# A graph transformer layer on one core: the join of run ends with early loads, an early forward scan, a narrower exponential and merges in alternating order

**Profiler page.** The page is one execution under the profiler, slowest core; times in us unless marked ns, Lnnn a source line. Parts: engine busy times, 40 slices in busy tenths (PEclk is TensorE's granted clock), DMA queues, the critical chain, the costliest instruction groups (busy, mean ns, idle before and its releaser), DMA issues. The chain is left out here.

```text
span 1920.7 us, 38901 instructions
## 1 busy us (share of the span) xinstructions
PE 1457.2 (76%) x10431; PEld 1310.6 (68%) x10432; DVE 1378.3 (72%) x3042; ACT 658.5 (34%) x1444; POOL 839.1 (44%) x889
## 2 busy tenths in 40 slices
PE   4765999997566666666666558699889888988885
PEld 2444888895455655555555436699888888888884
DVE  6896788866676777676767475877777777777763
ACT  0354333325355565555556245200011111111112
POOL 2000000000777777777777201000077777777771
PEclk9855899998678787877787669799999999999997
DMA  3222555541445454445443010144344444444441
GB/s 97 82 85 103 168 168 170 162 149 45 129 126 131 133 131 131 132 130 132 130 128 99 10 59 1 39 138 138 98 125 122 123 113 118 120 117 119 115 114 46
DMA packets 197283, 215.12 MB, mean 112 GB/s; under 512 B 36516, under 2 KB 176790, under 8 KB 197174
## 3 DMA queue, kind: packets, MB, share of 16 engines
q1 hardware_dynamic: 163734, 130.79, 23.2%
q0 software_dynamic: 33440, 82.96, 16.1%
HBM read 175.31 MB, written 38.32 MB: 111 GB/s over the span
## 5 line engine op out<-in xcount | busy, mean ns | idle before, releaser
L788 POOL DMA_INDIRECT gath<-h_rows,idx_stage x385 | 374.2, 972 | 332.3 <-DMA h_rows<-h 215.2
L773 POOL DMA_INDIRECT gath<-qv_rows,idx_stage x220 | 214.2, 974 | 427.8 <-DMA qv_rows<-qkv 361.1
L2332 PE MATMUL ps<-h,scratch 128*128 128x128 f32 x2750 | 321.6, 277 | 4.3 <-DVE scratch L1699 3.9
L2332 PEld LDWEIGHTS ps<-h,scratch 128*128 128x128 f32 x2750 | 316.6, 194 | 5.4 <-DVE scratch L1699 4.8
L1699 DVE TENSOR_TENSOR scratch<-score,ps 128x3200 f32<-128x3200 f32 x55 | 191.7, 3487 | 78.6 <-PE ps L2347 75.4
L773 POOL DMA_INDIRECT scratch<-qv_rows,idx_stage x220 | 212.9, 968 | 67.0 <-issue 64.9
L1828 ACT ACTIVATE qkv<-ps 128x800 uint16 x152 | 127.2, 837 | 229.3 <-PE ps L2154 229.2
L1928 ACT ACTIVATE gath<-gath 128x512 f32<-128x512 f32 x110 | 69.0, 630 | 396.5 <-DVE gath L1723 396.4
L2209 PE MATMUL ps<-qkv,hT 128*128 x880 | 158.9, 340 | 24.9 <-DVE hT L1394 18.0
L2347 PE MATMUL ps<-onehot,gath 128*128 128x128 f32 x880 | 122.7, 288 | 62.3 <-DVE onehot L915 40.8
L2209 PEld LDWEIGHTS ps<-qkv,hT 128*128 128x128 f32 x880 | 149.7, 254 | 29.2 <-issue 28.9
(11 more groups left out here) (329 smaller groups left out, 2251.5 us busy)
## 6 DMA issues: line engine op xcount, KB each, us to landing
gath<-sums_rows SPq DMA_DIRECT2D x200, 200.0 KB, 2.9
sums_rows<-qkv SPq DMA_DIRECT2D x152, 200.0 KB, 1.9
gath<-in_edge_attr SPq DMA_DIRECT2D x440, 64.0 KB
score<-dst_rows SPq DMA_DIRECT2D x110, 128.0 KB
gath<-h_rows,idx_stage POOLq DMA_INDIRECT x385
gath<-qv_rows,idx_stage POOLq DMA_INDIRECT x220
scratch<-qv_rows,idx_stage POOLq DMA_INDIRECT x220
score<-edge_src SPq DMA_DIRECT2D x55, 64.0 KB, 3.0
```

Source lines behind the costliest of these rows:

```text
L773: pool.indirect_dma_start(of_group(j)[:, u, :], None, qv_rows[:, :], bass.IndirectOffsetOnAxis(ap=idx_stage[:, j // RING, i:i + 1], axis=0 ...
L788: pool.indirect_dma_start(gath[:, i, 0:width], None, table[:, :], bass.IndirectOffsetOnAxis(ap=idx_stage[:, j // RING, i:i + 1], axis=0)). ...
L2332: i = pe.matmul(ps[:, B7:B7 + D], sel_home[home][:, b * P:(b + 1) * P], h[:, b, :], start=b == 0, stop=b == NW - 1)
```

**Timings so far.**

| what | value |
|---|---|
| time, median of three runs | 1918.67 us |
| the profiled execution: its own time, its span | 1922.28 us, 1920.7 us |
| busy share of the span: TensorE, VectorE, ScalarE, GpSimd | 76%, 72%, 34%, 44% |
| last add of the groups on VectorE (L1439) | starts 1071.14 us, 0.31 us |
| turns of the maxima on TensorE (L2256) | start 1072.97 us, 3.19 us for 16 passes |
| maxima plus penalties on VectorE (L1508) | start 1076.27 us |
| exponential on ScalarE (L1895), 8 x 880 | starts 1082.55 us, 0.94 us |
| maximum and sum products of the parts (L1525, L1526) | start 1088.56 and 1088.69 us, 0.22 us each |
| first instruction of the node factors (L1549) | starts 1108.99 us |
| copies of the groups' end rows (L1861, ScalarE), the last five | start 1055.93, 1058.74, 1062.98, 1065.79, 1068.59 us |
| DRAM stores of end rows (L675), the last two | issued 1066.52, 1069.33 us |
| loads of one block of end rows from DRAM (L659) | two issues of about 0.8 us each; 2.3 us to landing |

**Reference program.**

```python
h = jnp.maximum(_layernorm(x), 0.0)
q, k, v = ((h @ W).reshape(n, 8, 16) for W in (Wq, Wk, Wv))
scores = einsum('ehd,ehd->eh', q[row], k[col]) / sqrt(16)
smax = segment_max(scores, col, num_segments=n)
exp = jnp.exp(scores - smax[col])
ssum = segment_sum(exp, col, num_segments=n)
alpha = exp / (ssum[col] + 1e-08)
out = segment_sum(v[row] * alpha[..., None], col, num_segments=n)
attn = out.reshape(n, 128) @ Wo + bo
# then norm, a feed-forward layer, norm, and two more graph layers
```

**Change tried.** The store of end rows and the arithmetic of each step of the join stay. What differs:

- Blocks 0 to 6 of the end rows are loaded within three of the last seven groups (three, three and one block) in place of seven. Eight small loads of `pen_now` are added where the keys are loaded.
- TensorE turns blocks 0 to 6 without a wait for block 7, which goes to a bank of its own. VectorE scans forward over the first 840 ends, then over the last 40 with the carried maximum.
- The backward scan runs over ends 480 to 879, then 0 to 479; TensorE turns back each half as it comes. Only the joined maximum is turned back (8 columns a block).
- The difference and the exponential are formed after the turn, in 120 lanes x 64.
- Offsets of the merges are loaded in four lots of eight (two per half of the merges), the first before the parts are ready; merges alternate between the first and the second half of the list, and an add waits for the add before the last.

```diff
-        end_max, end_scan = (late_rows(PADDED)[0:HEADS, :] for _ in range(2))
-        end_both = late_rows(PADDED)[0:40, :]
-        end_all, end_factor = end_both[0:HEADS, :], end_both[32:32 + HEADS, :]
+        end_max, end_scan, end_all = (late_rows(PADDED)[0:HEADS, :] for _ in range(3))
...
+        small_parts = hT_wide[0:2 * BS, LINE - STEPS2 - NPB * HEADS:LINE - STEPS2]
+        assert at_[0] <= SUMS_AT and ROWS_AT + 3 * NS + 1 <= LINE - STEPS2 - NPB * HEADS
         onehot2 = gath[:, 0:16, :].rearrange("p s c -> p (s c)")
+        rows_max = gath[0:2 * BS, 16, 0:NPB * HEADS].rearrange("p (b e) -> p b e", e=HEADS)
+        EARLY_ENDS, HALF_ENDS = (NPB - 1) * 2 * BS, 4 * 2 * BS
+        HALF_MERGES, MERGE_LOAD = STEPS2 // 2, STEPS2 // 4
...
-        key_now, key_next, is_end = (sb(n_, [P, NPB]) for n_ in ("key_now", "key_next", "is_end"))
+        key_now, key_next, is_end, pen_now = (sb(n_, [P, NPB]) for n_ in ("key_now", "key_next", "is_end", "pen_now"))
...
+        def merge_order():
+
+            for part in range(2):
+                yield part, [(2 * (part * MERGE_LOAD + i) + half, part * MERGE_LOAD + i + half * HALF_MERGES, half * MERGE_LOAD + i)
+                             for i in range(MERGE_LOAD) for half in range(2)]
+
+        def load_merges(eng, merge_regs, which, part):
+
+            for half in range(2):
+                at = half * HALF_MERGES + part * MERGE_LOAD
+                eng.load(merge_regs[half * MERGE_LOAD:(half + 1) * MERGE_LOAD], merge_rows[0:1, which, at:at + MERGE_LOAD])
+
...
+                sp.dma_start(pen_now[0:wide, b:b + 1], end_pens[b * wide:(b + 1) * wide].rearrange("(p a) -> p a", a=1)).then_inc(sem("keys_in"), 16)
...
 
             def ends_stored(groups):
...
-                if not front and j < NPB - 1:
+                if not front and j < len(ENDS_LOADED_AT):
                     if j == 0:
                         sp.wait_ge(sem("a_onehotT"), NG)
                         sp.wait_ge(sem("ends_cleared"), 1)
-                    ends_stored((j + 1) * BS // U)
-                    load_ends(j, "ends_loaded")
-            assert NPB - 1 <= LATE_ADD and (NPB - 1) * BS <= (NG - 5) * U
+                    for b in ENDS_LOADED_AT[j]:
+                        ends_stored((b + 1) * BS // U)
+                        load_ends(b, "ends_loaded")
+            assert (NPB - 1) * BS == (NG - LATE_ADD + len(ENDS_LOADED_AT) - 1) * U
...
 
-            wide = 2 * BS
-            step(v.memset(end_both, 0.0))
+            wide, ends2 = 2 * BS, 2 * NS
+            step(v.memset(end_all[:, ends2:PADDED], 0.0))
+
+            def maxima(b0, b1, at):
+                step(v.tensor_tensor(end_max[:, b0:b1], ps[0:HEADS, at:at + b1 - b0], row_pens[:, b0:b1], ALU.add))
+
+            def forward(b0, b1):
+                step(v.tensor_tensor_scan(end_scan[:, b0:b1], row_break[:, b0:b1], end_max[:, b0:b1], NONE, ALU.add, ALU.max))
+
+            def backward(b0, b1):
+                v.tensor_tensor_scan(end_all[:, b0:b1][:, ::-1], row_break[:, b0 + 1:b1 + 1][:, ::-1], end_scan[:, b0:b1][:, ::-1],
+                                     NONE, ALU.add, ALU.max).then_inc(sem("x_less"), 1)
+
+            def carry(to, past, at):
+                step(v.scalar_tensor_tensor(to, past, row_break[:, at:at + 1], to, ALU.add, ALU.max))
+
+            v.wait_ge(sem("ends_turned"), 1)
+            maxima(0, HALF_ENDS, 0)
+            maxima(HALF_ENDS, EARLY_ENDS, BANK)
             settle()
-            v.wait_ge(sem("ends_turned"), 1)
-            for b0 in range(0, 2 * NS, 4 * wide):
-                n_ = min(4 * wide, 2 * NS - b0)
-                at = b0 // (4 * wide) * BANK
-                step(v.tensor_tensor(end_max[:, b0:b0 + n_], ps[0:HEADS, at:at + n_], row_pens[:, b0:b0 + n_], ALU.add))
+            forward(0, EARLY_ENDS)
+            v.wait_ge(sem("ends_turned"), 2)
+            maxima(EARLY_ENDS, ends2, B7)
             settle()
-            step(v.tensor_tensor_scan(end_scan[:, 0:2 * NS], row_break[:, 0:2 * NS], end_max[:, 0:2 * NS], NONE, ALU.add, ALU.max))
+            carry(end_max[:, EARLY_ENDS:EARLY_ENDS + 1], end_scan[:, EARLY_ENDS - 1:EARLY_ENDS], EARLY_ENDS)
             settle()
-            step(v.tensor_tensor_scan(end_all[:, 0:2 * NS][:, ::-1], row_break[:, 1:2 * NS + 1][:, ::-1], end_scan[:, 0:2 * NS][:, ::-1], NONE, ALU.add, ALU.max))
+            forward(EARLY_ENDS, ends2)
             settle()
-            v.tensor_tensor(end_factor[:, 0:2 * NS], end_max[:, 0:2 * NS], end_all[:, 0:2 * NS], ALU.subtract).then_inc(sem("x_less"), 1)
-
-            small = small_parts.rearrange("p (b q e) -> p b q e", q=2, e=HEADS)
+            backward(HALF_ENDS, ends2)
+            v.wait_ge(sem("x_less"), NBLK + 1)
+            carry(end_scan[:, HALF_ENDS - 1:HALF_ENDS], end_all[:, HALF_ENDS:HALF_ENDS + 1], HALF_ENDS)
+            settle()
+            backward(0, HALF_ENDS)
+            v.wait_ge(sem("ends_loaded"), (NPB - 1) * 32)
+            v.wait_ge(sem("last_loaded"), 32)
+            step(v.tensor_tensor(rows_max, raw_ends[:, :, 0:HEADS], pen_now[0:wide, :].unsqueeze(2).to_broadcast([wide, NPB, HEADS]), ALU.add))
+            settle()
+
+            merge_regs = [v.alloc_register(f"merge{i}") for i in range(HALF_MERGES)]
+            load_merges(v, merge_regs, 1, 0)
+            small = small_parts.rearrange("p (b e) -> p b e", e=HEADS)
+            turned = ps[0:wide, 2 * BANK:2 * BANK + NPB * HEADS].rearrange("p (b e) -> p b e", e=HEADS)
             v.wait_ge(sem("turned_back"), NBLK + 1)
-            step(v.tensor_copy(small_parts, ps[0:wide, 2 * BANK:2 * BANK + NPB * 2 * HEADS]))
-            settle()
+            v.tensor_tensor(small, rows_max, turned, ALU.subtract).then_inc(sem("x_less"), 1)
+            v.tensor_tensor(parts3[0:wide, :, 0:HEADS], turned, is_end[0:wide, :].unsqueeze(2).to_broadcast([wide, NPB, HEADS]), ALU.mult).then_inc(sem("parts_ready"), 1)
+            v.wait_ge(sem("p_local"), NBLK + 1)
+            v.tensor_tensor(parts3[0:wide, :, HEADS:2 * HEADS], small, raw_ends[:, :, HEADS:2 * HEADS], ALU.mult).then_inc(sem("parts_ready"), 1)
             for i_ in range(2):
                 bs = slice(4 * i_, 4 * i_ + 4)
                 v.tensor_tensor(parts3[0:wide, bs, 2 * HEADS:SW].rearrange("p b (e d) -> p b e d", d=HD),
                                 raw_ends[:, bs, 2 * HEADS:SW].rearrange("p b (e d) -> p b e d", d=HD),
-                                small[:, bs, 1, :].unsqueeze(3).to_broadcast([wide, 4, HEADS, HD]), ALU.mult).then_inc(sem("parts_ready"), 1)
-            v.tensor_tensor(parts3[0:wide, :, 0:HEADS], small[:, :, 0, :], is_end[0:wide, :].unsqueeze(2).to_broadcast([wide, NPB, HEADS]), ALU.mult).then_inc(sem("parts_ready"), 1)
-            v.tensor_tensor(parts3[0:wide, :, HEADS:2 * HEADS], small[:, :, 1, :], raw_ends[:, :, HEADS:2 * HEADS], ALU.mult).then_inc(sem("parts_ready"), 1)
-
-            merge_regs = [v.alloc_register(f"merge{i}") for i in range(STEPS2 // 2)]
-            for half in range(2):
-                v.load(merge_regs, merge_rows[0:1, 1, half * STEPS2 // 2:(half + 1) * STEPS2 // 2])
-                for i_ in range(STEPS2 // 2):
-                    s = half * STEPS2 // 2 + i_
-                    at = v.snap(merge_regs[i_], min_val=0, max_val=(NW - 1) * SW)
-                    v.wait_ge(sem("merge_mm"), s + 1)
-                    if s:
-                        v.wait_ge(sem("merged"), s)
+                                small[:, bs, :].unsqueeze(3).to_broadcast([wide, 4, HEADS, HD]), ALU.mult).then_inc(sem("parts_ready"), 1)
+
+            for part, order_ in merge_order():
+                if part:
+                    load_merges(v, merge_regs, 1, part)
+                for nth, s, r_ in order_:
+                    at = v.snap(merge_regs[r_], min_val=0, max_val=(NW - 1) * SW)
+                    v.wait_ge(sem("merge_mm"), nth + 1)
+                    if nth >= 2:
+                        v.wait_ge(sem("merged"), nth - 1)
                     to = sums[:, bass.DynSlice(at, SW)]
-                    v.tensor_tensor(to, ps[:, (3 + s % 4) * BANK:(3 + s % 4) * BANK + SW], to, ALU.add).then_inc(sem("merged"), 1)
+                    v.tensor_tensor(to, ps[:, (3 + nth % 4) * BANK:(3 + nth % 4) * BANK + SW], to, ALU.add).then_inc(sem("merged"), 1)
             v.wait_ge(sem("merged"), STEPS2)
 
             def node_factors():
...
-            a.wait_ge(sem("x_less"), NBLK + 1)
-            a.activation(end_factor[:, 0:2 * NS], end_factor[:, 0:2 * NS], ACT.Exp).then_inc(sem("p_local"), 1)
+            a.wait_ge(sem("x_less"), NBLK + 3)
+            a.activation(small_parts, small_parts, ACT.Exp).then_inc(sem("p_local"), 1)
             a.wait_ge(sem("f_args"), 1)
             a.activation(f_edge[:, :], f_edge[:, :], ACT.Exp).then_inc(sem("f_exp"), 1)
...
             pe.wait_ge(sem("ends_loaded"), (NPB - 1) * 32)
-            for b in range(NPB):
+
+            def turn_maxima(b, at):
```

(52 more changed lines are left out.)

**Effect.** The kernel now needs 0.63% less time.

The changed kernel takes 1909.06 us (median of five runs, 1907.12 to 1911.16) against 1919.15 us for the kernel before (1917.67 to 1919.92). The ratio is 0.9937, with a 95% interval from 0.9924 to 0.995. In a later set of runs on one chip it was 0.9931 (0.9914 to 0.9948). It is faster, by 10 to 13 us.

The account below looks back on a forecast made before the run. The prediction took the join's one serial chain to bound the kernel: 7.3 us off before the first merge and 2.6 us off the merges, together 9.9, less 0.9, gave 1909.7 us, with a range of 1907.0 to 1913.5.

Parts of the forecast that it names:

- The join is serial, and later layers keep what it gains: Join: one serial chain with nothing else beside it; every later layer waits for its sums, so savings come off the end.
- The start of the chain, the landing of the last block of end rows: Before the join: the last block's two loads still end issue at 1072.98 and land at about 1075.2 us, unmoved.
- From landing to first merge, 7.8 us: Join, turn to products: first merge near 1083.0 against 1090.31 us, 7.3 us off; backward scans 2.1, turn-back 1.7, products etc. 2.4.
- Merges, 18.65 us, become 16.0 us: Merges: TensorE sets the pace, eight at 0.54 and 24 at 0.38 us, plus 2.6 for tail and reload; 2.6 us off.
- The half clock itself: Start of the merges: TensorE begins at a granted clock near half, estimated 0.54 us a merge for eight merges.
- Stores that fall behind bunched loads, and small hops between engines, 0.9 us: Last groups and join: 0.9 us taken off the gain for small semaphore hops and stores behind the bunched loads.
- The slow outcome that the forecast feared: Last groups 5 us later, merges 20 us at half clock, early scans unhidden (4 us): about 1922 us; slower by over 0.2%, chance 0.02.
- The sum: Whole kernel: 7.3 and 2.6 us off, together 9.9, less 0.9 for hops and stores, giving 1909.7 us.

**Why the prediction came out as it did.**

The forecast was 1909.7 us with a range from 1907.0 to 1913.5; measured were 1909.06 us, ratio 0.9937 (0.9924 to 0.995). The main cause of the gain is that the join of run ends is one serial chain which nothing else overlaps, and that it became 13.1 us shorter: 40.4 us from the last copy of end rows to the node factors before, 27.3 us after. Three things did it, each undone alone in the changed kernel. Adds no longer wait for the add just before (from first merge to node factors 18.6 us in place of 14.2 when the wait is put back). Turns, maxima and forward scan are done ahead of the last load (5.9 us longer when held back). The difference and the exponential are formed after the turn in 120 lanes x 64, so that half of the turn back can run under the scan (4.1 us longer when they are put back in 8 lanes x 880, about 1.0 of which is a longer clearing that this edit brings with it). With all three undone at once the kernel took 1.0009 (0.9999 to 1.0019) of the time of the kernel before.

Point by point:

- **The join is serial, and later layers keep what it gains.** Held. The node factors started 14.86 us earlier (1108.99 to 1094.13), 13.14 of them from the join and 1.72 because this execution reached it earlier. The gather of the last layer started 14.9 us earlier (1390.8 to 1375.9).
- **The start of the chain, the landing of the last block of end rows, doesn't move and comes at about 1075.2, 6.6 us after the last copy.** This step failed. The forecast looked at the last store alone, and overlooked that in SyncE's queue the loads of block 6 stood between that store and the loads of the last block: with block 6 moved up, their issue ended 3.62 us after the last copy in place of 4.39. The landing was mis-sized too. The forecast counted the 2.3 us from issue to landing from the end of the issue, which made it about 0.8 us late: the block was turned 1.42 us after its issue had ended (1.3 to 1.5 us in the six other executions of the changed kernel and its variants). So the last block was turned 5.04 us after the last copy. Before, it was turned after 7.26 us, since its turn also stood behind seven others. Part of the gain went again with a late copy, below.
- **From landing to first merge, 7.8 us.** Measured 8.05 us, and 8.27 us when run again. Its terms were off by up to 0.6 us and partly cancelled. The backward scans and the turns back took 4.4 us and not 3.8, because TensorE was still at the first half when the second was ready; difference, exponential and products took 2.3 us and not 2.7. VectorE was late for the last block by about 0.4 us, as its early scan ended at 1072.69.
- **Merges, 18.65 us, become 16.0 us, with TensorE setting the pace once the adds are free.** The mechanism held, the size didn't: 14.17 us, so 4.5 us off and not 2.6. A merge took 0.48 us at a granted clock of 0.50, where the forecast estimated 0.54, and mostly 0.32 us at 1.00, where it had 0.375. Over 8 and 24 merges these two differences make about 1.8 us, which is the miss. The 0.375 came from a busy stretch before the change, 1.50 us for four merges, divided by four; within that stretch the products started 0.33 us apart, and the rest was the beginning of the first and the end of the last. That TensorE is the limit at full clock too shows in the last ten adds, each of which starts 0.15 us after its product ends. The half clock itself was forecast, and lasted about as long: through the first nine adds.
- **Stores that fall behind bunched loads, and small hops between engines, 0.9 us.** The mechanism was right and the size near: a copy idled 1.11 us for the store's buffer (0.45 to 0.91 us in five other executions with the same loads). With the loads spread over four groups the idle time was gone; the time of the kernel didn't show it (ratio 0.9947, 0.993 to 0.9963). The slow outcome that the forecast feared, copies 5 us late and half clock throughout, didn't come.
- **The sum.** The terms were 7.3 for the way to the first merge, 2.6 for the merges and 0.9 against, 9.0 us in all; the trace has 8.6 + 4.5 for the join, less about 1 for the late copy, 12 us. The medians differ by 10.1 us and, in the later runs, by 13.4 us; stages outside the join, which scatter by 2 to 3 us, stand between the two. That the forecast came within 0.7 us of the first median is therefore partly luck: its sum was some 3 us short of what the trace shows.

On waits inside VectorE the traces and the Trainium skill can be read together. Each add carries a semaphore increment, before the change and after it, and in the changed kernel, where products lay ready, adds came 0.28 us apart, a little less than their own length of 0.31 us: the signal left no gap. The Trainium skill states in "VectorE: DVE Perf Modes", section "The DRAIN you can't avoid", that eight copies with a semaphore after each took as long as with one after the last. The trace fits that, though no run here leaves the increments out. What left VectorE idle for 0.21 us an add was to wait for that signal: with the wait for the previous add the adds were 0.52 us apart.

The same engine shows a price for each instruction, however small: the carry of one column took 0.21 us, and the scan of 40 columns 0.23 us, against 1.90 us for 840, which by a straight line leaves about 0.15 us for a scan of no columns (an estimate from these two). The section "The TRN2 errata — SBUF-src ops pay a fixed extra latency per instruction" in the Trainium skill's "VectorE: DVE Perf Modes" states such a fixed cost for each instruction with a source in SBUF. The trace agrees that there is a fixed cost; no run here shows what it comes from. That is why cutting a scan in two pays only where one piece can be hidden: here 1.90 us of scan, 1.02 us of maxima and the turns, for 0.70 us of steps on the last block (1072.61 to 1073.31).

**What to carry to other kernels.**

- A chain of read-modify-write instructions on one engine runs at their latency, not their length, if each must wait for the one before. If the targets can be ordered so that neighbours never meet, wait for the one before the last: here the adds went from 0.52 us each to the pace of TensorE, 0.48 us and then 0.32 us, 4.4 us in all. That pays only up to the partner's own pace.
- When the last piece of data of a stage arrives late, do all other pieces' work up to that point, and look at the issuing queue for what stands in front of the last load. But a burst of loads there can hold up a store that others wait for.
- Read an engine's pace from start to start, not from a busy stretch divided by its count: 1.50 us for four merges gave 0.375 us where the products started 0.33 us apart. And the busier of two engines need not be the one that sets the pace: VectorE was busy for 4.23 of 4.50 us and yet each of its last ten adds had to wait for its product.

**What the runs showed of the hardware that was not expected.**

- A wait of a merge add on VectorE for the add just before it left VectorE idle for 0.21 us each time, with TensorE's granted clock at 0.50 and at 1.00. In the adds of the groups it was 0.24 us.
- A merge of two fp32 passes of 144 columns took 0.48 us at the 1.2 GHz level and mostly 0.32 us at the 2.4 GHz level. Twice the clock didn't halve it.
- VectorE's adds of 128x144, 0.31 us long, started 0.28 us apart where their products lay ready and they didn't wait for the add just before.
- Where both engines reload their offsets for the second half of the merges, in two instructions of eight, VectorE idled 1.31 us ahead of the next add. That was TensorE's reload: TensorE resumed 1.11 us after its last product ended, and the add followed its first product by 0.15 us. Before the change, with a single load of sixteen, VectorE idled 1.12 us, and there its own reload held it, since the product had ended 0.94 us before the add started.
